# The state-space scan of an eight-batch layer pair: two of the four softplus operations of VectorE go to GpSimd for 9 of 14 half batches

### Which function is being tuned?

```python
def _mamba(Z, in_proj_w, conv_w, conv_b, x_proj_w, dt_proj_w, dt_proj_b, A_log, D, out_proj_w):
    xz = jnp.einsum('bld,ed->ble', Z, in_proj_w)
    x, z = jnp.split(xz, 2, axis=-1)
    x = jax.nn.silu(_causal_dw_conv(x, conv_w, conv_b))
    x_dbl = jnp.einsum('bld,ed->ble', x, x_proj_w)
    dt, Bm, Cm = jnp.split(x_dbl, [DTR, DTR + DS], axis=-1)
    dt = jax.nn.softplus(jnp.einsum('blr,dr->bld', dt, dt_proj_w) + dt_proj_b)
    A = -jnp.exp(A_log)
    deltaA = jnp.exp(dt[..., None] * A)
    deltaBx = dt[..., None] * Bm[:, :, None, :] * x[..., None]
    def step(h, xs):
        dA, dBx, C = xs
        h = dA * h + dBx
        y = jnp.einsum('bdn,bn->bd', h, C)
        return (h, y)
    ...
x = L0_attn_Z
xn = _layernorm(x, axis=-1)
s = _L0_attn_ref(xn, ...)            # the scan, then a norm and an MLP
g = _silu(_L0_ffn_ref(xn, ...))      # 24 experts, two products each
x = x + s * g
...                                  # second layer: attention beside 128 experts
```

### Which lines change?

For the nine half batches of a table, ScalarE makes one operation more, (1+e)-1, and GpSimd makes the two subtractions that VectorE made: the lost part, and the correction of the logarithm. GpSimd starts them when the scans of a given step are done, and their place in its program is behind a given gather. VectorE then adds the correction to dt and multiplies by x one step later than GpSimd's turn, after the scans. ScalarE now waits for the dt of the half batch before (it waited for its product u), and for the u of four half batches before. The other half batches are as they were.

```diff
--- before.py
+++ after.py
@@ -311,6 +311,11 @@
 EVEN_FROM, EVEN_TO, FIRST_WINDOW = 22, 43, 26
 
 
+POOL_SOFTPLUS = {(1, 0): 3, (1, 1): 5, (2, 0): 11, (2, 1): 13, (3, 0): 19, (3, 1): 21, (6, 1): 45, (7, 0): 51, (7, 1): 53}
+AFTER_X = {6: [(1, 0)], 8: [(1, 1)], 15: [(2, 0)], 17: [(2, 1)], 23: [(3, 0), (3, 1)]}
+AFTER_R = {4: [(6, 1)], 10: [(7, 0)], 12: [(7, 1)]}
+
+
 def uneven(i):
 
     return not EVEN_FROM <= i < EVEN_TO
@@ -333,6 +338,7 @@
         dt = s.sb("dt", [P, 2, 2, L])
         u = s.sb("u", [P, 2, 2, L])
         lost = spare.sb("lost", [P, L])
+        less = spare.sb("less", [P, 1])
         logs = s.sb("logs", [P, 2, L])
         rest = logs[0:96, 0, :]
         mid = logs[0:96, 1, :].bitcast(BF16)[:, 0:L]
@@ -368,6 +374,8 @@
         gated = s.sem("gated")
         y_turned = s.sem("y_turned")
         yT_ready = s.sem("yT_ready")
+        pool_chain = s.sem("pool_chain")
+        correction = s.sem("correction")
         beside.scanned, beside.u_ready = scanned, u_ready
         block = ctx.enter_context(nc.Block())
 
@@ -411,12 +419,18 @@
                 act.wait_ge(dt_product, n + 1)
                 act.wait_ge(bc_done, b + 1)
                 if n:
-                    act.wait_ge(u_ready, n)
+                    act.wait_ge(dt_done, n)
+                if b >= 2:
+                    act.wait_ge(u_ready, n - 3)
                 nc.scalar.activation(dt[:, b % 2, h, :], p_x[:, :], ACT.Relu, bias=w["dt_b"][:, h:h + 1])
                 nc.scalar.activation(lost[:, :], p_x[:, :], ACT.Abs, bias=w["dt_b"][:, h:h + 1]).then_inc(mag_read, 1)
                 act.wait_ge(mag_read, n + 1)
                 link(nc.scalar.activation(logs[:, 0, :], lost[:, :], ACT.Exp, scale=-1.0))
-                nc.scalar.activation(lost[:, :], logs[:, 0, :], ACT.Identity, bias=1.0).then_inc(sum_ready, 1)
+                if (b, h) in POOL_SOFTPLUS:
+                    link(nc.scalar.activation(lost[:, :], logs[:, 0, :], ACT.Identity, bias=1.0))
+                    nc.scalar.activation(lost[:, :], lost[:, :], ACT.Identity, bias=less[:, 0:1]).then_inc(sum_ready, 1)
+                else:
+                    nc.scalar.activation(lost[:, :], logs[:, 0, :], ACT.Identity, bias=1.0).then_inc(sum_ready, 1)
                 nc.scalar.activation(logs[:, 1, :], logs[:, 0, :], ACT.Ln, bias=1.0).then_inc(ln_ready, 1)
 
             def take_yT(b, h):
@@ -595,6 +609,7 @@
             dve.wait_ge(exp_A, 1)
             nc.vector.tensor_scalar(negA[:, :, :], negA[:, :, :], -1.0, None, ALU.mult).then_inc(neg_A, 1)
 
+            nc.vector.memset(less[:, :], -1.0)
             nc.vector.memset(dA[:, :, :, 0:1], 0.0).then_inc(cleared, 1)
             for h in range(HALF):
                 ins = nc.vector.tensor_scalar(diagD[:, h, :], w["ident"], w["D"][:, h:h + 1], None, ALU.mult)
@@ -609,6 +624,15 @@
                 nc.vector.tensor_tensor(bc3[64:96, b % 2, :], rest[64:96, :], mid[64:96, :],
                                         ALU.subtract).then_inc(bc_done, 1)
                 dve.wait_ge(bc_done, b + 1)
+
+            def add_correction(b, h):
+                dve.wait_ge(correction, 1 + list(POOL_SOFTPLUS).index((b, h)))
+                nc.vector.tensor_tensor(dt[:, b % 2, h, :], dt[:, b % 2, h, :], lost[:, :], ALU.add).then_inc(dt_done, 1)
+
+            def times_x(b, h):
+                dve.wait_ge(dt_done, 2 * b + h + 1)
+                nc.vector.tensor_tensor(u[:, b % 2, h, :], dt[:, b % 2, h, :], xT[:, h, b * L:(b + 1) * L],
+                                        ALU.mult).then_inc(u_ready, 1)
 
             def softplus(b, h):
                 n = 2 * b + h
@@ -619,9 +643,7 @@
                 dve.wait_ge(ln_ready, n + 1)
                 link(nc.vector.tensor_tensor(lost[:, :], logs[:, 1, :], lost[:, :], ALU.subtract))
                 nc.vector.tensor_tensor(dt[:, b % 2, h, :], dt[:, b % 2, h, :], lost[:, :], ALU.add).then_inc(dt_done, 1)
-                dve.wait_ge(dt_done, n + 1)
-                nc.vector.tensor_tensor(u[:, b % 2, h, :], dt[:, b % 2, h, :], xT[:, h, b * L:(b + 1) * L],
-                                        ALU.mult).then_inc(u_ready, 1)
+                times_x(b, h)
 
             def gate(b):
                 dve.wait_ge(hc_used, 2 * PAIRS * (b + 1))
@@ -678,8 +700,13 @@
                         split_rest(b + 1)
                     if q == 1:
                         split_low(b + 1)
-                    if q in (3, 6):
-                        softplus(b + 1, (q - 3) // 3)
+                    for h in range(HALF):
+                        if (b + 1, h) in POOL_SOFTPLUS:
+                            if i == POOL_SOFTPLUS[b + 1, h] + 1:
+                                add_correction(b + 1, h)
+                                times_x(b + 1, h)
+                        elif q == 3 + 3 * h:
+                            softplus(b + 1, h)
                 yield
                 if i % 4 == 3 and uneven(i) or i == EVEN_FROM - 2:
                     yield
@@ -697,7 +724,16 @@
 
         @block.gpsimd
         def _(pool):
-            for _ in beside.pool(pool):
+            link = Chain(pool, pool_chain)
+
+            def softplus(b, h):
+                n = 2 * b + h
+                pool.wait_ge(ln_ready, n + 1)
+                pool.wait_ge(scanned, 2 * POOL_SOFTPLUS[b, h])
+                link(nc.gpsimd.tensor_tensor(lost[:, :], lost[:, :], logs[:, 0, :], ALU.subtract))
+                nc.gpsimd.tensor_tensor(lost[:, :], logs[:, 1, :], lost[:, :], ALU.subtract).then_inc(correction, 1)
+
+            for _ in beside.pool(pool, softplus):
                 pass
 
         @block.vector
@@ -1252,7 +1288,7 @@
         for i in range(2):
             sp.wait_ge(self.stored2[i], 16 * (E0 // 2))
 
-    def pool(self, pool):
+    def pool(self, pool, softplus):
         nc, r = self.nc, self.r
 
         def gather_x(e):
@@ -1310,6 +1346,8 @@
             gather_x(e)
         for e in range(E0):
             gather_x(e + self.AHEAD)
+            for b, h in AFTER_X.get(e + self.AHEAD, ()):
+                softplus(b, h)
             yield
         for i in range(2):
             pool.wait_ge(self.stored1[i], 16 * (E0 // 2))
@@ -1327,6 +1365,8 @@
         yield
         for e in range(E0):
             gather_r(e + self.AHEAD)
+            for b, h in AFTER_R.get(e + self.AHEAD, ()):
+                softplus(b, h)
             yield
 
     def tensor(self, pe):
```

### What did one profiled run look like?

The page is one execution under the profiler, slowest core; times in us unless marked ns, Lnnn a source line. Parts: engine busy times, 40 slices in busy tenths (PEclk is TensorE's granted clock), DMA queues, the critical chain, the costliest instruction groups (busy, mean ns, idle before and its releaser), DMA issues. The chain is left out here.

```text
span 1582.8 us, 21624 instructions
## 1 busy us (share of the span) xinstructions
PE 1301.0 (82%) x7298; PEld 897.0 (57%) x7304; DVE 1238.7 (78%) x2519; ACT 863.1 (55%) x2092; POOL 665.4 (42%) x600
## 2 busy tenths in 40 slices
PE   7968787979888668989953782499999999798897
PEld 5534344534334348878943552467677777465576
DVE  6669999989999999999923567769987555366677
ACT  5367576756988755665513346654554445243362
POOL 0036555334888556565443615039500221334200
PEclk9979999999898779999976896799999999899999
DMA  6004454552444224455450100300010332112101
GB/s 213 0 29 112 125 153 127 148 160 62 139 128 131 67 87 140 132 148 138 127 171 23 42 13 0 109 8 2 0 55 7 89 87 83 31 24 36 23 14 41
DMA packets 75747, 127.50 MB, mean 81 GB/s; under 512 B 11486, under 2 KB 38334, under 8 KB 75030
## 3 DMA queue, kind: packets, MB, share of 16 engines
q1 hardware_dynamic: 56182, 75.24, 15.9%
q0 software_dynamic: 19456, 50.88, 12.5%
HBM read 85.71 MB, written 40.37 MB: 80 GB/s over the span
## 5 line engine op out<-in xcount | busy, mean ns | idle before, releaser
L672 DVE TENSOR_TENSOR_SCAN sc_st<-sc_dA,sc_st 128x1024 f32<-128x1024 f32 x128 | 286.6, 2282 | 0.0
L2134 DVE COPY at_pT<-at_p_t 128x512 f32<-128x512 f32 (+1 forms) x192 | 109.3, 599 | 140.0 <-PE at_p_t L2016 99.8
L1264 POOL DMA_INDIRECT g_state<-xn_scratch,moe_tab x96 | 120.8, 1259 | 172.8 <-POOLq L99 101.2
L2029 PEld LDWEIGHTS at_p_o<-at_V,at_pT 128*128 128x128 f32 x1280 | 154.0, 194 | 34.4 <-issue 34.1
L444 ACT ACTIVATE sc_dA<-sc_dt,g_state 128x511 f32<-128x511 f32 x256 | 169.5, 712 | 7.3 <-DVE sc_st L672 5.3
L650 DVE TENSOR_TENSOR sc_st<-sc_st,sc_p_bc 128x1024 f32<-128x1024 f32 x128 | 155.5, 1216 | 17.6 <-PE sc_p_bc L501 12.3
L1304 POOL DMA_INDIRECT g_state<-r_scratch,moe_tab x96 | 126.6, 1319 | 79.8 <-PE e_bank L1403 52.6
L2029 PE MATMUL at_p_o<-at_V,at_pT 128*128 128x128 f32 x1280 | 155.3, 277 | 5.5 <-DVE g_state L2123 3.6
L640 DVE TENSOR_TENSOR sc_st<-sc_u,sc_p_bc 128x1024 f32<-128x1024 f32 x128 | 154.9, 1211 | 4.6 <-PE sc_p_y L532 3.5
L1996 PE MATMUL at_p_s<-att_xaT,at_qT 128*128 128x512 f32 (+3 forms) x512 | 156.0, 449 | 0.0
L501 PE MATMUL sc_p_bc<-sc_bc,mamba_sel 96*128 96x512 bf16 x256 | 103.9, 407 | 56.6 <-DVE sc_st L640 55.0
(11 more groups left out here) (301 smaller groups left out, 2591.3 us busy)
## 6 DMA issues: line engine op xcount, KB each, us to landing
y_scratch<-g_state SPq DMA_DIRECT2D x24, 768.0 KB
g_state<-W SPq DMA_DIRECT2D x48, 256.0 KB
r_scratch<-g_state SPq DMA_DIRECT2D x16, 512.0 KB, 4.1
y_scratch<-g_state SPq DMA_DIRECT2D x24, 192.0 KB
xn_scratch<-g_state SPq DMA_DIRECT2D x16, 256.0 KB, 4.3
g_state<-x SPq DMA_DIRECT2D x4, 512.0 KB, 6.7
g_state<-xn_scratch SPq DMA_DIRECT2D x8, 256.0 KB
g_state<-x SPq DMA_DIRECT2D x1, 2048.0 KB
```

What stands on the lines that cost most here:

```text
L672: nc.vector.tensor_tensor_scan(st[:, m % RS, :, :].rearrange("p a b -> p (a b)"), dA[:, m % 4, :, :].rearrange("p a b -> p (a b)"), st[:, ...
L1264: nc.gpsimd.indirect_dma_start(out=self.xg[:, e % 4, h, :], out_offset=None, in_=self.xn_rows, in_offset=bass.IndirectOffsetOnAxis(ap=r.ta ...
L2029: ins = nc.tensor.matmul(p_o[:, i, :], pT[:, n % 2, bank, c + (i - j) * P:c + (i - j + 1) * P], V[:, b % 2, j, h * D:(h + 1) * D], start=( ...
```

### How fast was the old version?

| what | value |
|---|---|
| median of 3 runs | 1584.72 us (1584.0 to 1585.86) |
| the profiled execution | 1584.58 us, its span 1582.8 us |
| VectorE busy, whole span | 1238.7 us (78%) |
| VectorE busy from 200 to 240 us | 39.83 of 40.00 us |
| VectorE busy from 570 to 710 us | 135.82 of 140.00 us |
| TensorE busy in the same two stretches | 35.19 of 40.00 us, 126.34 of 140.00 us |
| GpSimd busy, whole span | 665.4 us (42%) |
| mean granted TensorE clock | 0.914 of full speed |

### Faster or slower?

Run time went up by 0.53%.

The change makes the kernel slower. Ten runs of it have a median of 1593.26 us (1587.64 to 1594.93), ten of the kernel before 1583.93 us (1580.89 to 1587.69). The ratio is 1.0053, with a 95% interval of 1.004 to 1.0066, so about 8.4 us are lost where 10 were to be won. The profiled execution took 1589.2 us, with a span of 1587.4 us.

The account below looks back on a forecast made before the run. The prediction took VectorE to bound the scan stage: 12.9 us saved, less 2 us for meetings with scans and 0.5 us for ScalarE's later start, gives 10.4 us, about 1574.0 us, between 1569 and 1581 us.

Parts of the forecast that it names:

- VectorE bounds the scan, and the two subtractions are worth 12.9 us.: Scan stage: VectorE is busy almost without gap, so removing 1.43 us for each of nine half batches saves 12.9 us.
- GpSimd needs 1.2 us for 512 columns.: GpSimd's subtractions: estimated 1.2 us each, 2.4 us a pair, from 2.36 us for 1024 columns.
- A meeting of the pair with the scans costs 0.4 us, on some five of nine: 2 us.: VectorE's scans: a pair running into them costs about 0.4 us, on some five of nine, 2 us in all.
- Five of nine would meet.: Scan steps: pairs starting early fit beside four products of about 4.5 us; late logarithms make some five of nine meet scans.
- VectorE does not wait for GpSimd, as it takes the correction a step later.: VectorE's addition: it takes the correction only a step later, so GpSimd being late costs no wait.
- The gathers behind GpSimd's work are asked for steps ahead.: GpSimd's program: gathers queued behind its work are requested steps ahead; no cost was entered in the sum.
- ScalarE's later start costs TensorE half a microsecond four times.: Second halves: ScalarE starting about 0.7 us later may hold TensorE's turning of y 0.5 us four times; 0.5 us was subtracted.
- The way named for the other side: Pair and scans shut each other out: 9 x 2.4 = 21.6 us against 12.9, about 1593 us; slower by over 0.2%: 0.07.

### Why was the prediction wrong?

The forecast was 1574.0 us (1569 to 1581 us), faster; measured was 1593.26 us, slower by 0.53% (about 8.4 us).

**The main cause** is that GpSimd's two subtractions for a half batch (the pair) ran into VectorE's scans in all nine half batches, and gave back most of what VectorE had saved. The nine steps' scans took 11.0 us more than their 4.47 us each, against a saving of 9 x 1.43 = 12.9 us; VectorE's busy time stayed at 1238.1 us (1238.7 us before). With the subtractions made on one column of 512, and every wait as in the change, the kernel was 14.3 us faster than the change and 5.9 us faster than the one before (ratio 0.9963), with VectorE busy for 1228.0 us. Most of that is the scans: with the work kept and only the gathers put ahead of two pairs the ratio was 1.0014 (0.9994 to 1.0034), still 8.1 us (between 3.5 and 13 us) above the 0.9963 (0.9942 to 0.9984) without the work. **The second cause**, which turned a draw into a loss, is the place of the pair in GpSimd's program: gathers of rows for the experts stood behind it in the last phase. With two pairs moved behind the next gather and nothing else, the ratio went from 1.0053 to 1.0014, 6.2 us. The sum is -9.4 us for the saving as measured alone, +11.0 us for the scans, +6.2 us for the gathers, so +7.8 us, where 8.4 us were measured. The first and the last term are each known to about 4 us only, so that it comes out so closely is in part luck.

Point by point:

- *"VectorE bounds the scan, and the two subtractions are worth 12.9 us."* Right in kind. With nobody making them the ratio was 0.9941 (0.9915 to 0.9967), 9.4 us; whether it is 12.9 us the intervals don't tell.
- *"GpSimd needs 1.2 us for 512 columns."* Right: 1.27 to 1.30 us in all nine pairs when they ran beside the products, and in the change for every subtraction that started outside the scans.
- *"A meeting of the pair with the scans costs 0.4 us, on some five of nine: 2 us."* This is the step that failed. It was 0.92 to 1.94 us, on all nine, 11.0 us. The 0.4 us came from the longest scan of the trace before, 2.65 us against 2.27 us. That scan met only the tail of a GpSimd addition (timeline of the kernel before):

```profile
561.05 2.36 POOL L1296 TENSOR_TENSOR g_state<-g_state,moe_ln_b 128x1024 f32<-128x1024 f32 x1
...
562.90 4.83 DVE L672 TENSOR_TENSOR_SCAN sc_st<-sc_dA,sc_st 128x1024 f32<-128x1024 f32 x2
```

The addition ran on for 0.51 us after the scan had started, and the scan lost 0.38 us, three quarters of that. A whole subtraction of 1.28 us in its way would have been priced at about 1 us by the same rows. And about 1 us it was: in the change a scan that had to let a subtraction pass, whole or nearly so, took 3.19 to 3.29 us instead of 2.27 us, in all nine steps; a subtraction that started inside a scan took 2.0 to 3.14 us, as it ended some 1.1 us after that scan. Where both subtractions came ahead of a scan in this way, the two scans took up to 6.41 us instead of 4.47 us. The Trainium skill says in GPSIMD Engine Reference, section Specifications, that GpSimd shares its SBUF interfaces with VectorE and contends with VectorE instructions that have two SBUF inputs. The trace agrees: the scans, with two inputs in SBUF, were stretched, and the products, with one of theirs in PSUM, kept their 1.21 us.
- *"Five of nine would meet."* It was nine. The start was misread for the first halves too. GpSimd could begin only when ScalarE's logarithm was there, at the earliest 2.9 us into the 4.5 us of the four products (at 230.19 us in one window that began at 227.25 us), and its pair needs 2.6 us. With the pair one step later, where the logarithm was long ready, eight of nine steps had their scans at 4.47 us and the kernel was 9.5 us faster than the change (ratio to before 0.9993), with all the work still done; a part of that is the gathers' place, which was moved too.
- *"VectorE does not wait for GpSimd, as it takes the correction a step later."* Right: no wait of VectorE's addition for GpSimd is listed.
- *"The gathers behind GpSimd's work are asked for steps ahead."* Wrong in the last phase, a term put at nothing that cost 6.2 us (between 2.4 and 10 us). Behind the last pair TensorE waited for gathered rows at 714 and 730 us, 1.67 and 1.53 us, and VectorE then for TensorE, 0.78 and 1.16 us; the kernel before has no such waits, nor has the one with two pairs behind the next gather. At step 52 VectorE waited 7.9 us in the change, 6.4 us with nobody making the pair, 0.9 us before the change, and 3.1 us with the next gather ahead of the pair. Why the last of these is so low stays open: the rows of that gather, asked for at 674.9 us in the change, were first used at 694.7 us.
- *"ScalarE's later start costs TensorE half a microsecond four times."* The place was another: ScalarE's sixth operation lengthened a gap of TensorE at step 51 from 1.72 to about 2.6 us, and its granted clock there went from 1.00 to 0.66 (0.83 without the pair, 1.00 again, with a gap of 1.82 us, when that operation was also left out; but 0.83 with a gap of 1.83 us when only the six half batches of batches 1 to 3 were moved). In the traces VectorE's wait at step 52 was 6.4 us with that operation and no pair, and 3.0 us without both. The Trainium skill, in TensorE: Matmul & The Clock Gate, part 1, describes a gate that passes half or all of a 2.4 GHz clock by how busy the engine has been; the trace agrees, with eight products at 1.91 us after the gap and at 1.04 us elsewhere. What the operation is worth in the whole time stays open: with no pair made, the ratio was 0.9935 (0.9911 to 0.996) without it and 0.9941 (0.9915 to 0.9967) with it.
- *The way named for the other side* was 1593 us, by pair and scans shutting each other out at 2.4 us each. As a mechanism that is what the rows show: each held the other up for about a whole operation. But on average only half of a pair stood in a scan's way, 1.2 us each, as the rest ran beside the products or behind the scans. That left 12.9 - 11.0 = 1.9 us of the saving; the time came out at 1593 us because of the gathers, which that sum did not hold, and that is luck.

What stays open: how the loss at step 22, where VectorE waits in all kernels and TensorE for gathered rows (5.2 us before, 7.1 us after, 8.8 us with the pair a step later), divides between the pair, the store that the gather waits for and the kernel being ahead.

### What carries over to other kernels?

Before work goes to GpSimd beside a busy VectorE, look at which VectorE instructions it will meet. Here the same pair cost the scans 1.2 us a time and the products, which read one operand from PSUM, next to nothing, so it has to fit beside the products; judge that by when its inputs are ready, and not by when that stretch begins. Count what stands behind it in GpSimd's program as well: moving two pairs behind the next gather was worth 6.2 us. And before a row is used as the price of two engines meeting, look at how long they met in it: 0.38 us was the price of 0.51 us, and not of a whole operation.

### What did the runs show of the hardware?

- A GpSimd subtraction of 128x512 f32 and VectorE's scans over two SBUF operands (2.27 us each) took turns. The subtraction took 1.28 us alone or beside VectorE products with an operand in PSUM, and kept it when a scan started while it ran; the scan then lost a little less than what was left of the subtraction (1.07 us left, 0.93 us lost, in step 11; an addition before the change had 0.51 us left, and 0.38 us were lost). Started inside a scan, it took 2.0 to 3.14 us, until about 1.1 us after that scan, and the next scan took 3.29 us. Two subtractions cost two scans up to 2.2 us.
- In two pairs (steps 21 and 53) both subtractions started inside scans, but the second started in the last scan and ended behind it. These pairs cost the scans only 1.02 and 1.04 us, their own subtractions taking 2.64 and 3.14, and 2.01 and 3.14 us.
- VectorE's busy time shows the saving nearly cancelled by this: 17 instructions fewer, 0.6 us less.
- Over ten microseconds around a gap of TensorE the granted clock was 1.00 with gaps of 1.72 and 1.82 us, 0.83 with one of 1.83 us, 0.83 with one of 2.58 us in four kernels, and 0.66 with one of 2.59 us in the change itself. One ScalarE operation more went with the longer gaps.
